# First batch's projection and norm in the tail of the first attention, the second batch's in the first expert step

## The diff under test

`Early` does the projection, statistics, root, scaling and transposes of batch 0 inside `stage_attend`, after the last row maximum; its six TensorE steps are placed at fixed offsets by `arrange`. Batch 0 is groups 0 to 7, the share of `divide(0)`. `Projection` does the projection of batch 1 in the first step of the first expert layer, whose chunks are now in natural order (`IN_ORDER`: chunks 0 and 1 are batch 0). The norm of chunks 2 and 3 follows in steps 0 and 1. The pair attention keeps its mixed chunks: its first two need chunks 0 and 2 of the expert layer and are normed in step 3, its last two need chunk 3 as well and are both normed in the pair attention's first step. The expert weights are loaded during the attention.

```diff
+EARLY_PE = ((3200.0, 450.0), (4500.0, 450.0), (8500.0, 900.0), (10500.0, 900.0), (21000.0, 450.0), (22500.0, 450.0))
+EARLY_ROOT = 14000.0
...
+        if tail == NEVER and not todo_max and not todo_rows:
+            tail = dve
+        if early_pe and now >= tail + early_pe[0][1][0]:
+            n, (_, ns) = early_pe.pop(0)
+            array.enter("whole")
+            array.whole(ns)
+            pe_order.append(("early", n))
+            continue
...
-            if g >= COPIED_LATE:
+            if (g, half) >= (COPIED_LATE, int(early)):
...
+class Early:
+    def project(self, pe, banks, half):
+        pe.wait_ge(self.oT_ready.sem, self.oT_ready.at(1))
+        for j in range(CHUNK):
+            t = half * CHUNK + j
+            last = pe.matmul(banks[:, 1, half, j * P:(j + 1) * P], self.oT[:, t * P:(t + 1) * P], self.w_out,
+                             start=True, stop=True)
+        last.then_inc(self.product.sem, 1)
...
+    def copy_normed(self, dve, banks):
+        for half in range(HALVES):
+            dve.wait_ge(self.turned.sem, self.turned.at(HALVES + half + 1))
+            dve.tensor_copy(self.xT[:, half * CW:(half + 1) * CW], banks[:, 0, half, :])
...
             for item in SIDE_ORDER:
                 side(item)
-            divide(0)
-            for g in range(COPIED_LATE, GROUPS - 1):
-                for half in range(HALVES):
-                    copy_sums(g, half)
+            last = divide(0)
+            if early:
+                last.then_inc(early.divided.sem, 1)
+                early.add(dve, side_ps)
+                early.scale(dve)
+                early.copy_normed(dve, side_ps)
+            else:
+                copy_sums(COPIED_LATE, 0)
+            copy_sums(COPIED_LATE, 1)
             divide(1)
...
+class Projection:
+    def product(self, pe, half):
+        pe.wait_ge(self.shared.turn_copied.sem, self.shared.copied_at["sums", HALVES - 1])
+        if half:
+            pe.wait_ge(self.added.sem, self.added.at(half))
+        for j in range(CHUNK):
+            t = half * CHUNK + j
+            last = pe.matmul(self.shared.small_ps[:, j * P:(j + 1) * P], self.oT[:, t * P:(t + 1) * P], self.w_out,
+                             start=True, stop=True)
+        last.then_inc(self.product_ready.sem, 1)
...
+                if k == FIRST and c == 0:
+                    if m in (1, 3):
+                        projection.turn(pe, m // 2)
+                    if m in (6, 8):
+                        projection.product(pe, m // 2 - 3)
+                if (k, c, m) == (FIRST, 1, 8):
+                    first.route_pe(pe, 1)
...
-            norms[0].turn(pe, 0)
-            norms[0].turn(pe, 1)
-            stages[0].head_pe(pe, None)
-            stages[0].route_pe(pe, 0)
+            first.route_pe(pe, 0)
+            first.head_pe(pe, None)
...
+            def in_first(c, e):
+                if c == 0 and e in (4, 5):
+                    projection.add(dve, e - 4)
+                if c == 0 and e == 6:
+                    projection.wait_added(dve)
+                    for at in (2, 3):
+                        norms[0].stats(dve, at)
+                if c == 1 and e == 1:
+                    for at in (2, 3):
+                        norms[0].scale(dve, at)
+                if c == 1 and e == 5:
+                    first.route_dve(dve, 1)
+                if c == CHUNKS - 1 and e == -1:
+                    first.wait_final(dve, CHUNKS - 2)
+                    for at in (0, 1):
+                        norms[1].stats(dve, at)
```

More of the change, by code:

```diff
@@ L883, in arrange @@
                 if hidden:
+                    if early and ("early",) not in pool_order and used[g, i] >= tail + EARLY_ROOT:
+                        pool_order.append(("early",))
                     pool_order.append(("pick", g, i))
@@ L911, in stage_attend, with rolled @@
+def rolled(half, shift):
+    first = (half * CW - shift) % SEQ
+    w = min(CW, SEQ - first)
+    return [(first, w, 0)] + ([(0, CW - w, w)] if w < CW else [])
+def stage_attend(core, rotary, stacks, v_tok, o_tok, early=None):
     nc = core.nc
@@ L935, in stage_attend @@
     side_at = {item: n for n, item in enumerate(SIDE_ORDER)}
-    RING = [item for item in ACT_ORDER if item[0] != "copy"]
+    RING = [item for item in ACT_ORDER if item[0] in ("exp", "turn")]
     bank_of = {item: n for n, item in enumerate(RING)}
@@ L1102, in _ @@
                     weigh(*item[1:])
+                elif item[0] == "early":
+                    step, half = divmod(item[1], HALVES)
+                    if step == 0:
+                        pe.wait_ge(side_free.sem, side_free.at(len(SIDE_ORDER)))
+                        early.turn_sums(pe, side_ps, half)
+                    elif step == 1:
+                        early.project(pe, side_ps, half)
+                    else:
+                        early.turn_normed(pe, side_ps, half)
                 else:
@@ L1260, in _ @@
                     pick(*item[1:])
+                elif item[0] == "early":
+                    early.root(pool)
                 else:
@@ L1292, in _ @@
                     load(b + 2)
+                if early and b == GROUPS - 2:
+                    early.load(sp)
             sp.wait_ge(rows_stacked.sem, rows_stacked.at(ROWS_DMA * len(BATCHES)))
@@ L1890 @@
 ROUTE_TILES = TILES // 2
+IN_ORDER = [list(range(CHUNK * c, CHUNK * (c + 1))) for c in range(CHUNKS)]
 TILE_OF = [[b * SEQ_TILES + PAIRED * c + r for b in range(BATCH) for r in range(PAIRED)] for c in range(CHUNKS)]
@@ L1942, in __init__ @@
         self.STEPS = 5 if second_eps is None else 14
[L1943 to L1949, removed]
+        self.stats_ready = core.counted("norm_stats_ready", CHUNKS - first)
+        self.moments_ready = core.counted("norm_moments_ready", CHUNKS - first)
+        self.step = core.counted("norm_root_step", self.STEPS * (CHUNKS - first))
+        self.rooted = core.counted("norm_rooted", CHUNKS - first)
+        self.normed_ready = core.counted("norm_chunk_ready", CHUNKS - first)
+        self.tiles = tiles
+        self.own = core.sbuf(ctx, "chunk_stats", [P, TILES, 6])
         self.moments = core.sbuf(ctx, "moments", [P, CHUNKS, CHUNK, 2])
@@ L1957, in stats @@
     def stats(self, dve, c):
[L1958 to L1965, removed]
+        for t in self.tiles[c]:
+            last = dve.bn_stats(self.own[:, t, :], self.core.x[:, t, :])
+        last.then_inc(self.stats_ready.sem, 1)
+        dve.wait_ge(self.stats_ready.sem, self.stats_ready.at(c - self.first + 1))
+        for j, t in enumerate(self.tiles[c]):
+            last = dve.bn_aggr(self.moments[:, c, j, :], self.own[:, t, :])
         last.then_inc(self.moments_ready.sem, 1)
     def root(self, pool, c):
-        done = [c * self.STEPS]
+        done = [(c - self.first) * self.STEPS]
         def then(ins):
@@ L1997, in scale @@
     def scale(self, dve, c):
-        n = self.k * CHUNKS + c
-        dve.wait_ge(self.rooted.sem, self.rooted.at(c + 1))
+        n = self.shared.norms.index(("norm", self.k, c))
+        dve.wait_ge(self.rooted.sem, self.rooted.at(c - self.first + 1))
         if n >= 2:
[L2002 to L2005, removed]
+            dve.wait_ge(self.shared.turn_filled.sem, self.shared.filled_at[self.shared.norms[n - 2]])
+        for j, t in enumerate(self.tiles[c]):
+            last = dve.tensor_scalar(self.shared.normed[:, n % 2, j, :], self.core.x[:, t, :],
                                      self.moments[:, c, j, 0:1], self.rstd[:, c, j:j + 1], ALU.subtract, ALU.mult)
@@ L2009, in turn @@
     def turn(self, pe, c):
-        pe.wait_ge(self.normed_ready.sem, self.normed_ready.at(c + 1))
-        self.shared.wait_empty(pe, ("norm", self.k, c))
+        pe.wait_ge(self.normed_ready.sem, self.normed_ready.at(c - self.first + 1))
+        item = "norm", self.k, c
+        self.shared.wait_empty(pe, item)
+        n = len(self.shared.norms)
+        self.shared.norms.append(item)
         for j in range(CHUNK):
-            last = pe.transpose(self.shared.turn_ps[:, j * P:(j + 1) * P], self.shared.normed[:, c % 2, j, :],
+            last = pe.transpose(self.shared.turn_ps[:, j * P:(j + 1) * P], self.shared.normed[:, n % 2, j, :],
                                 self.core.ident)
@@ L2030, in wait_xT, with __init__, turn, copy @@
     def wait_xT(self, engine, c):
+        if c < self.first:
+            return
         engine.wait_ge(self.shared.turn_copied.sem, self.shared.copied_at["norm", self.k, c])
+class Projection:
+    def __init__(self, core, ctx, shared, o_tok, w_out, shift):
+        self.core, self.shared, self.o_tok, self.w_out, self.shift = core, shared, o_tok, w_out, shift
+        self.product_ready = core.counted("late_product_ready", HALVES)
+        self.added = core.counted("late_added", HALVES)
+        self.oT = core.sbuf(ctx, "late_oT", [P, SEQ])
+    def turn(self, pe, half):
+        self.shared.wait_empty(pe, ("sums", half))
+        for j in range(CHUNK):
```

(209 more changed lines are left out.)

190 lines of the change are left out of this document (138 added, 52 removed).

## The computation

```python
x = x + rotary_attention(layernorm(x))       # 16 heads of 8; x @ Wo.T + bo at its end
x = x + experts(layernorm(x))                # 8 experts, top 2 by sigmoid, squared relu
x = x + pair_attention(layernorm(x))         # over the two batches, 16 heads of 64
x = x + experts(layernorm(x))
x = x + recurrence(layernorm(x))
x = x + lora_experts(layernorm(x))
x = x + alibi_attention(layernorm(x))
x = x + lora_experts(layernorm(x))

def experts(x):                              # on all tokens, weighted by the router
    topw, sel = top_k(sigmoid(x @ router_w.T), 2)
    topw = topw / (topw.sum(-1) + 1e-20)
    h = square(relu(einsum('td,edw->tew', x, W1e)))
    return einsum('ted,te->td', einsum('tew,ewd->ted', h, W2e), combine(topw, sel))
```

## The kernel as it stood

| | |
|---|---|
| time, median of three | 1106.19 us |
| profiled execution | 1114.48 us, span 1112.7 us |
| TensorE (PE) busy | 941.8 us, 85% of the span |
| VectorE (DVE) busy | 697.6 us, 63% |
| ScalarE (ACT) busy | 589.6 us, 53% |
| GpSimd (POOL) busy | 170.0 us, 15% |
| granted clock of TensorE, whole span | 0.895 |

### One profiled run, no edit

The page is one execution under the profiler, slowest core; times in us unless marked ns, Lnnn a source line. Parts: engine busy times, 40 slices in busy tenths (PEclk is TensorE's granted clock), DMA queues, the critical chain, the costliest instruction groups (busy, mean ns, idle before and its releaser), DMA issues. The chain is left out here.

```text
span 1112.7 us, 18081 instructions
## 1 busy us (share of the span) xinstructions
PE 941.8 (85%) x6684; PEld 478.3 (43%) x6684; DVE 697.6 (63%) x1511; ACT 589.6 (53%) x1121; POOL 170.0 (15%) x364
## 2 busy tenths in 40 slices
PE   4416999999986999898999669975799999996898
PEld 2212333333234777455777354542333333223554
DVE  4969889998125464676565463344899999415332
ACT  1221668778843666223766513333348877882232
POOL 0130212222112111110110100003022222221000
PEclk9655799999967999999999879987589999998799
DMA  4023111100004000000000000015211110001000
GB/s 98 30 92 79 31 32 58 31 3 3 1 1 161 1 1 1 1 1 1 1 2 1 1 34 1 0 25 169 45 43 47 31 31 3 2 1 35 1 17 21
DMA packets 22427, 31.56 MB, mean 28 GB/s; under 512 B 5808, under 2 KB 14384, under 8 KB 22064
## 3 DMA queue, kind: packets, MB, share of 16 engines
q1 hardware_dynamic: 22344, 30.46, 9.3%
HBM read 22.71 MB, written 7.34 MB: 27 GB/s over the span
## 5 line engine op out<-in xcount | busy, mean ns | idle before, releaser
L1193 ACT ACTIVATE probs<-score_ps 128x512 f32<-128x512 f32 (+2 forms) x640 | 310.2, 571 | 80.3 <-PE score_ps L1064 78.2
L1127 DVE TENSOR_REDUCE negmax<-side_ps 128x2 f32<-128x1024 f32 (+3 forms) x256 | 285.6, 1170 | 25.4 <-PE side_ps L1029 24.3
L1064 PE MATMUL score_ps<-q_stack,k_stack 54*128 54x512 bf16 (+3 forms) x768 | 169.1, 350 | 6.1 <-ACT probs L1193 3.1
L1087 PE MATMUL sums_ps<-probs,v_tok 128*9 128x512 f32 (+3 forms) x1536 | 166.0, 512 | 1.2 <-ACT sums L1183 1.1
L1029 PE MATMUL side_ps<-k_stack,q_stack 54*128 54x512 bf16 (+3 forms) x768 | 140.7, 368 | 9.8 <-DVE negmax L1127 8.6
L1231 POOL TENSOR_SCALAR_AFFINE_SELECT probs<-probs 128x512 f32<-128x512 f32 (+1 forms) x120 | 78.3, 668 | 288.5 <-ACT probs L1193 281.2
L2168 PEld LDWEIGHTS banks<-w_moe,square 128*128 128x128 f32 x768 | 101.5, 193 | 46.7 <-issue 42.5
L2225 DVE SCALAR_TENSOR_TENSOR x<-banks,share,x 128x128 f32<-128x128 f32 x256 | 71.8, 344 | 79.0 <-PE banks L2168 78.2
L2168 PE MATMUL banks<-w_moe,square 128*128 128x128 f32 x768 | 102.5, 277 | 0.9 <-ACT square L2207 0.8
L2153 PE MATMUL banks<-xT,w_moe 128*128 128x512 f32 x192 | 100.5, 608 | 0.0
L1064 PEld LDWEIGHTS score_ps<-q_stack,k_stack 54*128 54x128 bf16 x768 | 55.2, 96 | 98.6 <-ACT probs L1193 76.3
(11 more groups left out here) (223 smaller groups left out, 1202.4 us busy)
## 6 DMA issues: line engine op xcount, KB each, us to landing
parts_rot<-parts SPq DMA_DIRECT2D x4, 768.0 KB, 3.7
parts_ali<-parts SPq DMA_DIRECT2D x4, 768.0 KB, 5.9
w_pair<-w_pair SPq DMA_DIRECT2D x1, 2561.0 KB, 12.0
w_lora<-w_lora SPq DMA_DIRECT2D x2, 906.0 KB, 4.7
w_moe<-w_moe SPq DMA_DIRECT2D x1, 1540.0 KB, 6.3
q_stack<-parts_rot SPq DMA_DIRECT2D x16, 96.0 KB
k_stack<-parts_rot SPq DMA_DIRECT2D x16, 96.0 KB
q_stack<-parts_ali SPq DMA_DIRECT2D x16, 96.0 KB
```

Of the source, the lines that this page charges most:

```text
L1064: last = pe.matmul(score_slot(m)[:, at:at + b - a], k_stack[own(s), first + kt * P:first + (kt + 1) * P], q_stack[own(s), first + a:first ...
L1087: last = pe.matmul(sums_ps[j * SLOT:j * SLOT + DH + 1, a - half * CW:b - half * CW], v_tok[:, g * GROUP + j, kt, :], probs[:, (g * N + i) ...
L1127: last = dve.tensor_reduce(negmax[:, :, pair, first:first + step * (len(segments) - 1) + 1:step], bank[:, :, 0:len(segments) * n_keys * P] ...
L1193: act.activation(probs[:, u % PROBS_RING, j, 0:w], score_slot(m)[:, 0:w], ACT.Exp).then_inc(exp_done.sem, 1)
```

## Timing with the edit

Run time went down by 0.6%.

The change takes the kernel from 1106.19 us to 1100.54 us (medians of five runs each; 1097.94 to 1101.07 after). The ratio is 0.994, with a 95% interval of 0.9924 to 0.9955. So it is faster, by 5.65 us between the medians, and the forecast was 12.

A forecast was written before the change was run, and what follows sets the result against it. The prediction took TensorE and the waits between engines to bound the kernel where the change acts. Its terms, -22.3 + 5.1 + 3.1 + 1.8 = -12.3 us, gave 1094.0 us, with a range of 1087 to 1101.

The forecast's parts named there:

- The bridge goes away: Between the attention's last division and the expert layer's first relu: of 24.9 us about 2.6 stay, so 22.3 us go.
- The tail pays for the early work: First attention's tail: 32 more matmul records on a full TensorE cost 4.1 us, plus 1.0 us for changes of tiling.
- 1.0 us in it for changes of tiling: First attention's tail: 1.0 us added to the 4.1 us of 32 matmul records.
- The expert layer's first step pays 3.1 us: First expert step: 24 more matmul records cost 3.1 us, since TensorE sets its pace.
- The pair attention pays 1.8 us: Pair attention's first step: a second root of 5.8 us on GpSimd puts dy at about 467.7, 1.8 us late.
- The strongest way to be slower: Attention's tail: VectorE copies the last two groups' sums late, TensorE's weighing stalls longer than the bridge was; about 1112 us.

## Review

### Why the prediction was right in direction and too large

The kernel went from 1106.19 to 1100.54 us, and 1094 had been forecast: faster, as said, by less than half of what was said. The main cause of the missing gain is the pair attention, which the change lengthens by 7.1 us, since two of its norms now fall into its first step in place of one: with one of the two norms in its first step left out, the kernel took 1093.86 us, and the stretch from the pair attention's first to its last product fell from 76.58 to 69.49 us, which is what it took before the change.

- **The bridge goes away (right, 1.7 us too much).** The forecast left 2.6 us of the serial way from the attention's last division to the first relu, for barrier, router and sigmoid. Measured: 25.09 to 4.52 us. The step missed that the relu also needs the expert layer's first product, which the change puts behind the router; ScalarE waits 1.68 us for it, while TensorE's clock is 0.69.

- **The tail pays for the early work (right in kind, 5.1 us forecast, 2.9 measured).** The early work is the first batch's projection and norm, done in the tail of the attention. With it taken out, the tail is 47.09 us in place of 50.11. The step took TensorE as full, 27.13 of 28.00 us, at a clock of 0.76. The 1.0 us in it for changes of tiling was set without a row, and no run shows it. And the row of the full TensorE came from an execution 8.3 us above the median; in a second trace of the kernel before the clock is 1.00 from 291 us on, and TensorE has 3.25 us idle in the tail's last 20.2. Also, the clock falls to 0.50 for 3 us in the tail both in the kernel before and with the early work taken out, and with the early work it stays at 1.00 there. So the early work may win back some of its time; no run parts this from the idle time.

- **The expert layer's first step pays 3.1 us (right, nearly).** Measured +2.73 us over the layer, on a TensorE that is busy for 97.56 of 98.30 us. The step counted the 24 matmul records of the second batch's projection that come in, and not the four transposes of a pair attention's norm that leave the layer (20 such transposes before, 3.0 us; 16 after, 2.4 us).

- **The pair attention pays 1.8 us (wrong: 7.1).** The term was the lateness of dy, the difference of the two batches that TensorE multiplies, behind a second inverse root on GpSimd. That lateness is there and was sized well: between the pair attention's second product on VectorE and the start of dy's matmul there are 9.17 us before and 11.24 us after, 2.07 us more. Three things were left out. First, TensorE idles for 1.34, 0.96 and 1.66 us in that stretch and then runs at half rate: the product of dy takes 3.75 us for 1.88, another 1.87 us. The two make up the 3.9 us by which the second to third product grew (11.17 to 15.09). Second, the second chunk's transposes go into a tile that had none: query and product of dy start 2.16 us apart in that tile before the change and 4.22 us apart after, 2.06 us more, since the context's transposes share the bank and wait for ScalarE's copy. Third, the matmuls at the start of that tile still run at the low clock: from the tile's product on VectorE to the query's product there are 4.11 us before and 5.22 after, 1.1 us more. Together 2.07 + 1.87 + 2.06 + 1.1 = 7.1 us, of which 4.1 us are waits and 3.0 us the clock. That the second norm brings the 7.1 us is shown by the run without it; the split is read from one trace of each kernel. With dy made ahead of the roots and the last chunk scaled one tile later, the kernel took 1098.15 us and the pair attention 75.36 us: the wait for dy was gone, but other products ran at the low clock, so whether the 3.0 us belong to the changed order stays open.

- **The strongest way to be slower (did not come).** VectorE was feared to come late to the attention sums of the last groups, behind the early work. It had waited 4.11 us for TensorE when it copied the first of these (304.52), so the early work ended in time.

With the measured terms the sum is 2.92 - 20.57 + 2.73 + 7.10 = -7.8 us, inside the measured interval (0.9924 to 0.9955 of 1106.19 is 8.4 to 5.0 us less); the medians differ by 5.65 us, and ten further executions of the kernel before spread from 1105.27 to 1110.93. That the total came within 7 us of the forecast is in part luck: the tail, read from an execution 8.3 us above the median, was priced 2.2 us too high, which hides a part of the 5.3 us by which the pair attention was priced too low.

On the page "PSUM — Partial Sum Buffer", section "Engine vs sequencer instructions", the Trainium skill states that matmuls start and complete in program order and that the queues of ScalarE, VectorE and GpSimd are strictly first in, first out. The trace agrees for GpSimd: dy could have been made long ahead, but stood behind the second root and was made at 446.20 us. Once it was placed ahead of the roots it was made at 422.71 us, and the distance from the second to the third product fell from 15.09 to 11.44 us.

### What to carry to other kernels

A norm that is moved from a stage that is full on TensorE into one that lives on a chain between engines does not keep its price: here its four transposes took 0.6 us in the expert layer, and it cost 7.1 us in the pair attention. When a change reorders data for one stage, follow it to the stage that needs the old order, and price there every engine's queue and every shared bank, not only the one wait that comes to mind. And look at the time of the traced execution first: one that is 0.75% above its median can show a full engine that another execution does not.

### What was not expected of the hardware

After TensorE's waits of 1.34, 0.96 and 1.66 us within 5.3 us, four 128x512 float32 matmul records took 3.75 us for 1.88, a ratio of 2.0; the granted clock was 0.50 there, that is the lower of TensorE's two clocks (1.2 for 2.4 GHz). On the page "Advanced Engine Details and Errata", section "Clock Domains", the Trainium skill says that the array's clock is gated to 1.2 GHz when it is idle. This row agrees with that.

But when dy was made ahead of the roots, the same slowdown appeared one tile earlier and one tile later (3.23 and 3.28 us), and the pair attention kept a third of the gain: 1.2 of 3.65 us. In the earlier tile TensorE had the same work and the same wait in the 5.7 us ahead in both kernels. These are the rows of the changed kernel:

```profile
433.35 0.66 PE L2534 MATMUL turn_ps<-const,context 128*128 128x128 f32 x4 [2.33 <-DVE context L2654]
433.84 1.88 PE L2499 MATMUL banks<-w_pair,dy 128*128 128x512 f32 x4
```

Here a wait of 2.33 us is followed by a product of 1.88 us, and in the other kernel a wait of 2.34 us by one of 3.23 us; over the 2.4 us from these transposes on the clock is 1.00 and 0.67. So the wait just ahead does not decide the clock alone. In the tail of the kernel without the early work the clock fell to 0.50 from 284 to 287 us, after 3 us in which TensorE had been busy for 2.56. So on this kernel a few microseconds of clock can appear in one place and go from another when work is moved, and a difference of 1 to 2 us between two orders of the same work, seen in one trace of each, is not yet a property of the order.
